# Three ways of splitting a dense block's weights, in a Perceiver layer on one core

## The diff under test

In dense blocks there is no whole unit any more: all four units are split. The last unit of each dense block (and also the second, in the last three) gets its low part from VectorE in place of GpSimd, eight steps ahead of TensorE. The plain copy of the attention output for the whole unit is gone, and its high and low parts grow from 384 to 512 columns. The first preparation covers 12 units, not 16, and buffer slots move from whole units (6 to 5) to split ones (6 to 7). Three VectorE operations on 128x1 operands that had two tensor inputs become tensor_scalar operations whose second input is a scalar column.

```diff
@@ -17,10 +17,10 @@
 EARLY_SLOTS = 3
 WT_SLOTS = 10
 TP_BANKS = 3
-WHOLE_SLOTS, TURN_SLOTS = 6, 6
-TURN_LEAD, HIGH_LEAD, LOW_LEAD = 14, 10, 9
+WHOLE_SLOTS, TURN_SLOTS = 5, 7
+TURN_LEAD, HIGH_LEAD, LOW_LEAD, DVE_LOW_LEAD = 14, 10, 9, 8
 REFILL = 12
-PREPARED = 16
+PREPARED, PREPARED_FIRST = 16, 12
...
         if kind == "ctx":
             return 0
+        if kind == "dense":
+            return 0
         return WHOLE_MOST if kind in "kv" and i == 0 else WHOLE_LEAST
 
     whole = [u % TB < whole_units(u // TB) for u in range(NU)]
+
+    dve_low = [BLOCKS[u // TB][0] == "dense" and (u % TB == TB - 1 or u % TB == 1 and u // TB >= NB - 3)
+               for u in range(NU)]
+    n_dve_low = [sum(dve_low[:u]) for u in range(NU)]
...
-        aT_full = sb("aT_full", [P, ATT_SLOTS, WHOLE_MOST, P])
-        aT_hi = sb("aT_hi", [P, ATT_SLOTS, TB - WHOLE_LEAST, P], F32R)
-        aT_lo = sb("aT_lo", [P, ATT_SLOTS, TB - WHOLE_LEAST, P], F32R)
+        aT_hi = sb("aT_hi", [P, ATT_SLOTS, TB, P], F32R)
+        aT_lo = sb("aT_lo", [P, ATT_SLOTS, TB, P], F32R)
...
-                eng.wait_ge(turned_lo_ready, n_low[u] + 1)
+                wait_low(eng, u)
+
+        def wait_low(eng, u):
+
+            if dve_low[u]:
+                eng.wait_ge(dve_lo_ready, n_dve_low[u] + 1)
+            else:
+                eng.wait_ge(turned_lo_ready, n_pool_low[u] + 1)
...
-                eng.wait_ge(turned_lo_ready, n_low[u] - TURN_SLOTS + 1)
+                wait_low(eng, split_units[n_split[u] - TURN_SLOTS])
...
-                    if not whole[u]:
+                    if not whole[u] and not dve_low[u]:
...
-            lows_to(NC + PREPARED)
+            lows_to(NC + PREPARED_FIRST)
...
-                    if whole[u]:
-                        full = aT_full[:, a, c, :]
-                    else:
-                        hi, lo = aT_hi[:, a, c - whole_units(b), :], aT_lo[:, a, c - whole_units(b), :]
+                    hi, lo = aT_hi[:, a, c, :], aT_lo[:, a, c, :]
...
-                    for t in range(w, TB):
+                    for t in range(TB):
                         if n == 0:
                             wait_unit_ready(pe, units[t])
                         hi, _, w_hi, w_lo = operands(t, s)
-                        nc.tensor.matmul(dst[:, s], hi, w_hi, start=(n == 1 and t == w), stop=False)
+                        nc.tensor.matmul(dst[:, s], hi, w_hi, start=(n == 1 and t == 0), stop=False)
                         nc.tensor.matmul(dst[:, s], hi, w_lo, start=False, stop=False)
                     if n == 0:
                         pe.wait_ge(aT_ready, NQ)
-                    for t in range(w):
-                        if n == 0:
-                            wait_unit_ready(pe, units[t])
-                        mm = nc.tensor.matmul(dst[:, s], aT_full[:, a, t, :], turned(units[t])[:, s],
-                                              start=False, stop=False)
-                        if n == 1:
-                            mm.then_inc(unit_used, 1)
-                    for t in range(w, TB):
+                    for t in range(TB):
                         _, lo, w_hi, _ = operands(t, s)
                         mm = nc.tensor.matmul(dst[:, s], lo, w_hi, start=False, stop=(t == TB - 1))
                         if n == 1:
...
-            turned_highs_to(NC + PREPARED)
+            turned_highs_to(NC + PREPARED_FIRST)
...
-                    w = whole_units(BLOCKS.index(("dense", i)))
-                    nc.scalar.activation(aT_hi[:, i % ATT_SLOTS, 0:TB - w].rearrange("p h t -> p (h t)"),
-                                         aT_out[:, w * P:], ACT.Copy).then_inc(aT_hi_ready, 1)
+                    nc.scalar.activation(aT_hi[:, i % ATT_SLOTS].rearrange("p h t -> p (h t)"),
+                                         aT_out[:], ACT.Copy).then_inc(aT_hi_ready, 1)
...
+            def turned_low(u):
+                dve.wait_ge(turned_hi_ready, n_low[u] + 1)
+                nc.vector.tensor_tensor(wt_lo[:, n_split[u] % WT_SLOTS, :], turned(u),
+                                        wt_hi[:, n_split[u] % WT_SLOTS, :].bitcast(F32),
+                                        ALU.subtract).then_inc(dve_lo_ready, 1)
...
-            turns_to(NC + PREPARED - TB)
+            turns_to(NC + PREPARED_FIRST - TB)
             dve.wait_ge(x_exp_ready, NCTX)
             link(nc.vector.tensor_reduce(x_tot[:, 0:1], x_sum[:, 0:NCTX - 1], AX_X, ALU.add))
             dve.wait_ge(x_shrink_ready, 1)
-            link(nc.vector.scalar_tensor_tensor(out=x_tot[:, 1:2], in0=x_tot[:, 0:1], scalar=x_shrink[:],
-                                                in1=x_sum[:, NCTX - 1:NCTX], op0=ALU.mult, op1=ALU.add))
+            link(nc.vector.tensor_scalar(x_tot[:, 1:2], x_tot[:, 0:1], x_shrink[:], x_sum[:, NCTX - 1:NCTX],
+                                         ALU.mult, ALU.add))
             link(nc.vector.reciprocal(x_scale[:, 1:2], x_tot[:, 1:2]))
-            link(nc.vector.tensor_tensor(x_scale[:, 0:1], x_scale[:, 1:2], x_shrink[:], ALU.mult))
-            turns_to(NC + PREPARED)
+            link(nc.vector.tensor_scalar(x_scale[:, 0:1], x_scale[:, 1:2], x_shrink[:], None, ALU.mult))
+            turns_to(NC + PREPARED_FIRST)
...
-                    link(nc.vector.tensor_tensor(row_sum[:, 1:2], x1_sum[:, 0:1], x1_sum[:, 1:2], ALU.add))
+                    link(nc.vector.tensor_scalar(row_sum[:, 1:2], x1_sum[:, 0:1], x1_sum[:, 1:2], None, ALU.add))
...
+                if step + DVE_LOW_LEAD < NU and dve_low[step + DVE_LOW_LEAD]:
+                    turned_low(step + DVE_LOW_LEAD)
...
-                    w = whole_units(BLOCKS.index(("dense", i)))
-                    nc.vector.tensor_copy(aT_full[:, a, 0:w].rearrange("p h t -> p (h t)"), aT_out[:, 0:w * P])
-                    nc.vector.tensor_tensor(aT_lo[:, a, 0:TB - w].rearrange("p h t -> p (h t)"), aT_out[:, w * P:],
-                                            aT_hi[:, a, 0:TB - w].rearrange("p h t -> p (h t)").bitcast(F32),
+                    nc.vector.tensor_tensor(aT_lo[:, a].rearrange("p h t -> p (h t)"), aT_out[:],
+                                            aT_hi[:, a].rearrange("p h t -> p (h t)").bitcast(F32),
                                             ALU.subtract).then_inc(aT_ready, 1)
```

More of the change, by code:

```diff
@@ L74, in perceiver_layer_kernel @@
     n_low = [n - NC for n in n_split]
+    n_pool_low = [n - d for n, d in zip(n_low, n_dve_low)]
     n_whole = [sum(whole[:u]) for u in range(NU)]
@@ L196, in perceiver_layer_kernel @@
         turned_lo_ready = sem("turned_lo_ready")
+        dve_lo_ready = sem("dve_lo_ready")
         unit_used = sem("unit_used")
@@ L494, in last_block @@
             def last_block(a):
-                w = whole_units(NB - 1)
                 units = [TB * (NB - 1) + t for t in range(TB)]
@@ L501, in operands @@
                     at = n_split[units[t]] % WT_SLOTS
-                    return aT_hi[:, a, t - w, :], aT_lo[:, a, t - w, :], wt_hi[:, at, s], wt_lo[:, at, s]
+                    return aT_hi[:, a, t, :], aT_lo[:, a, t, :], wt_hi[:, at, s], wt_lo[:, at, s]
                 for n, dst in enumerate((dense, dense_last)):
```

## What the kernel has to compute

```python
x = x + _L0_xattn_ref(_layernorm(x), ctx_4096)          # x 128x512, ctx 2048x512
x = x + _L0_attn_ref(_layernorm(x), w_qkv, w_dense)      # w_qkv 6144x512, w_dense 512x4096
x = x + _L0_ffn_ref(_layernorm(x), W_gate, W_up, W_down) # 1792x512, 1792x512, 512x1792
```

## Where the time went without the edit

| what | us |
|---|---|
| time, median of three runs | 158.19 |
| the profiled execution, its own time | 157.32 |
| its span | 155.5 |
| TensorE busy | 149.6 (96%) |
| VectorE busy | 101.7 (65%) |
| ScalarE busy | 96.2 (62%) |
| GpSimd busy | 75.7 (49%) |
| VectorE busy from 80 to 90, 90 to 100, 100 to 110 us | 8.28, 8.18, 8.41 of 10 |
| ScalarE busy in the same stretches | 7.03, 7.28, 8.04 of 10 |
| VectorE's tensor_scalar on 128x1 operands at 41.68 us | 0.21 |
| VectorE's product of the first hidden tile, end | 138.77 |
| first gate and up products begin on TensorE | 132.33 |
| first transposes of the hidden tile begin on TensorE | 139.23 |

### Its profile

The page is one execution under the profiler, slowest core; times in us unless marked ns, Lnnn a source line. Parts: engine busy times, 40 slices in busy tenths (PEclk is TensorE's granted clock), DMA queues, the critical chain, the costliest instruction groups (busy, mean ns, idle before and its releaser), DMA issues.

```text
span 155.5 us, 2513 instructions
## 1 busy us (share of the span) xinstructions
PE 149.6 (96%) x817; PEld 110.2 (71%) x819; DVE 101.7 (65%) x254; ACT 96.2 (62%) x220; POOL 75.7 (49%) x70
## 2 busy tenths in 40 slices
PE   6799999999999999999999999999999998999993
PEld 2598887446656768878786877778697784455992
DVE  0778779798789195797878878887843245114232
ACT  3445559925028785996959869595977111997320
POOL 2010000599618779497796969879697101000000
DMA  5999999999999999999999999999999998000002
GB/s 143 318 393 347 219 227 228 226 227 228 227 228 227 224 228 224 225 227 223 225 226 223 224 227 220 219 223 212 250 237 238 236 261 181 4 0 0 0 2 67
DMA packets 66445, 31.36 MB, mean 202 GB/s; under 512 B 23040, under 2 KB 64256, under 8 KB 66432
## 3 DMA queue, kind: packets, MB, share of 16 engines
q1 hardware_dynamic: 66288, 30.94, 98.9%
q10 hardware_dynamic: 144, 0.26, 0.5%
HBM read 25.43 MB, written 0.26 MB: 165 GB/s over the span
## 4 chain that ended last, share of the span: by engine, by line
PE 82%; issue 7%; DMA 3%; DVE 2%; POOL 2%; ACT 1%; SPq 1%; POOLq 0%; DVEq 0%
PE bank L475 11%; PE bank L490 9%; PE bank L492 9%; PE bank L491 9%; PE bank L648 8%; PE bank L425 8%; PE bank L538 7%; PE bank L590 5%; PE bank L607 4%; PE bank L381 3%; DMA raw<-in_ctx 3%; PE bank L671 2%; PE bank L669 2%; POOL wt_lo L356 2%; PE bank L409 1%
## 5 line engine op out<-in xcount | busy, mean ns | idle before, releaser
L356 POOL TENSOR_TENSOR wt_lo<-turned_split,wt_hi 128x512 fp32r<-128x512 f32 x58 | 72.9, 1289 | 33.9 <-ACT wt_hi L702 33.7
L702 ACT ACTIVATE wt_hi<-turned_split 128x512 fp32r<-128x512 f32 x58 | 34.6, 622 | 4.0 <-PE bank L486 2.8
L831 DVE STREAM_TRANSPOSE turned_split<-raw 128x512 f32<-128x512 f32 x50 | 32.7, 683 | 0.0
L490 PE MATMUL bank<-wt_hi,xT_hi 128*128 128x512 f32 x44 | 22.6, 514 | 0.0
L772 ACT ACTIVATE p_sb<-p_sb,s_negmax 128x128 f32<-128x128 f32 x32 | 12.5, 391 | 8.8 <-DVE s_negmax L951 8.8
L492 PE MATMUL bank<-wt_hi,xT_lo 128*128 128x512 f32 x44 | 17.4, 395 | 0.0
L491 PE MATMUL bank<-wt_lo,xT_hi 128*128 128x512 f32 x44 | 17.2, 392 | 0.0
L694 ACT ACTIVATE wt_hi<-bank 128x512 fp32r<-128x512 f32 x16 | 9.3, 598 | 10.6 <-PE bank L381 6.8
L475 PE MATMUL bank<-turned_whole,xT_full 128*128 128x512 f32 x28 | 14.1, 595 | 0.1
L831 DVE STREAM_TRANSPOSE turned_whole<-raw 128x512 f32<-128x512 f32 x18 | 12.2, 681 | 1.5 <-DMA raw<-in_L_attn_w_dense 1.3
L838 DVE TENSOR_TENSOR wt_lo<-bank,wt_hi 128x512 fp32r<-128x512 f32 x16 | 10.7, 686 | 3.2 <-ACT wt_hi L694 3.2
(11 more groups left out here) (136 smaller groups left out, 294.0 us busy)
## 6 DMA issues: line engine op xcount, KB each, us to landing
raw<-in_L_attn_w_qkv SPq DMA_DIRECT2D x36, 256.0 KB, 6.8
raw<-in_L_attn_w_dense SPq DMA_DIRECT2D x32, 256.0 KB, 6.9
raw<-in_ctx SPq DMA_DIRECT2D x3, 1024.0 KB, 9.8
ffn_wt<-in_L_attn_w_qkv SPq DMA_DIRECT2D x12, 256.0 KB, 6.9
raw<-in_ctx SPq DMA_DIRECT2D x4, 256.0 KB, 4.0
x_sb<-in_x ACTq DMA_DIRECT2D x1, 256.0 KB, 3.7
out<-raw SPq DMA_DIRECT2D x2, 128.0 KB, 1.8
ffn_wt<-in_L_ffn_W_gate SPq DMA_TRANSPOSE x1, 13.2
```

The lines of the kernel that those rows point to most:

```text
L356: nc.gpsimd.tensor_tensor(wt_lo[:, n_split[u] % WT_SLOTS, :], turned(u), wt_hi[:, n_split[u] % WT_SLOTS, :].bitcast(F32), ALU.subtract).th ...
L490: nc.tensor.matmul(dst[:], hi, w_hi, start=first, stop=False)
L702: nc.scalar.activation(wt_hi[:, n_split[u] % WT_SLOTS, :], turned(u), ACT.Copy).then_inc(turned_hi_ready, 1)
L831: nc.vector.transpose(turned(u).rearrange("p (j b) -> p j b", b=32), part).then_inc(unit_turned, 1)
```

## A guess before measuring

TensorE, busy without gaps in the dense blocks, was taken to set the pace. Its 1.2 us and VectorE's 0.25 us bring the feed-forward about 1.45 us earlier; down weights limit the gain to 1.3 us: 156.9 us, range 155.8 to 158.4.

## On the chip

Change in run time: +2.8%.

The changed kernel takes 162.4 us (median of six runs, 161.33 to 164.0), the kernel before 157.65 us beside it (157.14 to 158.71). The ratio is 1.0276, with a 95% interval of 1.0231 to 1.0322: slower by 2.8%. The ratio leaves out the slowest run of the changed kernel, 164.0 us.

What follows compares the result with a forecast made beforehand.

Steps and rivals of the forecast that it cites:

- The added work (a high on ScalarE, a low on VectorE per dense block) fits into their idle time: Dense blocks: a high of some 0.6 us on ScalarE and a low of some 0.7 us on VectorE fit idle time.
- Preparing 12 units moves nothing on the path: First preparation: 12 units move nothing on the path, since TensorE then set the end of the cross attention.
- Three fp32r products in place of one whole unit save 0.17 us in each of seven dense blocks: Dense blocks on TensorE: three products take 0.69 us, a whole unit 0.86; seven blocks save 1.2 us.
- The last block, said to cost the same: Last dense block, in halves: the whole unit and the split form were said to cost the same.
- A 128x1 sum as tensor_scalar saves 0.25 us on the path: VectorE's sum before the second normalization: 0.46 us becomes an estimated 0.2 us, saving 0.25 us.
- The down weights as a limit on the gain: Feed-forward: saturated transfers land at 131.44, so ScalarE's casts, begun at 132.40, can move up by only 0.96 us.
- The strongest way to the other side: VectorE and GpSimd lows delay each other; TensorE waits some 0.5 us per dense block: 160.0 us; slower by over 1%: 0.12.

## Afterwards

### Why the prediction was wrong

The prediction was 156.9 us, faster by 1.3 us; the kernel became slower, 162.4 us against 157.65.

**The main cause** is that the change puts more work into the queues of ScalarE and VectorE ahead of things that TensorE needs soon, and takes away the spare buffer slots that hid such delays. TensorE's work did not grow (149.6 us busy before and after); its waits did. The largest is for ScalarE's copy of the last query projection: TensorE's weight loads waited 2.64 us for it (its products 2.22), against 0.80 in the kernel before. With the lows of the dense blocks given back to GpSimd the kernel took 160.11 us (ratio 1.0116 where all of the change has 1.0276) and that wait was 1.90 us; with two more slots for turned units besides, 1.10 us. The stretch between the scores of the last two head groups went in these steps from 9.66 to 8.92 to 8.11 us, with 7.59 before the change. The 0.5 us that stay go with one high more, and a wider high of the attention output, on ScalarE ahead of the copy: from the first exponential to the copy it took 3.6 us in all three kernels and 3.11 before. So this stretch lost 0.74 us by the VectorE lows, 0.81 by VectorE's turns waiting for slots, and 0.5 by ScalarE's added work.

Over the whole kernel the VectorE lows are the largest part that a single edit gave back, about 1.6 of 2.8 per cent as timed. The profiles give them less, 1.42 of the 4.39 us lost between the second and the third normalization. What remains is 1.51 us between the second normalization and the first scores, and, with every dense unit split, 1.33 us between the scores of the last two head groups and 0.78 after them, less the 0.65 us gained ahead of these. No run had the splitting alone.

**"The added work (a high on ScalarE, a low on VectorE per dense block) fits into their idle time"** is the step that failed. Busy shares were the wrong measure: VectorE was 8.2 to 8.4 of 10 us busy before, and it takes its work in order. A low made eight units early, needed by nobody for a while, stood before the masked scores, which TensorE needed at once by way of the exponentials and the copy. With the VectorE lows put into the kernel before, the whole unit kept and 12 units prepared, it took 160.0 us (ratio 1.0112), against a ratio of 1.0018 with 12 prepared alone. The low was priced at 0.7 us and took 0.93 in the mean, up to 1.77 where GpSimd's low ran beside it. Splitting also used up the slots: highs 10 units ahead with 10 slots made ScalarE wait 1.85 us for TensorE's current unit, in front of the last exponentials. With 11 slots that wait was 0.23 us, and the last stretch shrank from 17.20 to 16.01 us.

**"Preparing 12 units moves nothing on the path"** was wrong in the trace and small in the time. With this part alone the kernel took 158.07 us, the kernel before 157.97; but the first projection copy came late behind four highs, at a cost of 1.12 us, of which 0.45 came back as the second normalization started earlier. In the changed kernel the cost was 1.51 us; with 16 units prepared in it, and a sixth slot for whole units, that was gone, and the time was 161.23 us where the changed kernel has 162.4. In its profile later waits took most of this back: from the second to the third normalization it needed 93.08 us, the changed kernel 93.37.

**Three fp32r products in place of one whole unit save 0.17 us in each of seven dense blocks**: right. One product kept 0.23 us from start to start. With no lows on VectorE, the stretch from the scores of the first head group to those of the seventh, with four dense blocks and no wait for a projection copy in it, took 53.22 us for 53.87, so 0.65 us less where four times 0.17 is 0.68. The last block, said to cost the same, took 3.21 us for 3.41, from its first product in halves to TensorE's next work (129.68 to 132.89, 125.50 to 128.91). In the changed kernel a late projection copy at 79 us took the gain back: that stretch took 53.90 us.

**A 128x1 sum as tensor_scalar saves 0.25 us on the path**: the operation was sized right, 0.46 us became 0.21, but in the changed kernel it moved nothing on the path. With 12 units prepared and the old form it took 0.16 us, and the second normalization started equally early, at 41.89 us against 41.93; in both kernels VectorE then waited, 0.32 and 0.26 us, for TensorE's last product of the cross attention. What made the old form long was GpSimd's low beside it, and with 12 prepared GpSimd was idle then. With 16 prepared the new form does save: it took 0.21 us while GpSimd made lows, in the changed kernel with 16 units.

**The down weights as a limit on the gain** never came up: they landed at about 132.5 us, and the casts began at 136.38 behind the late normalization.

**The strongest way to the other side**, a VectorE low slowed by GpSimd's that delays turns and softmax, named at 160.0 us, has the mechanism of the largest loss and was given too little weight. It did not come as 0.5 us in each dense block: the loss stood in two places, at 79 us and, mostly, at 113 us. The waits for slots, the loss ahead of the first scores and the clock were not in it.

The clock adds to the median. In two of the changed kernel's runs the mean granted clock was 0.989 and the spans were 160.8 and 161.0 us, in three it was 1.0 and the spans 159.5 to 159.9. In a run with 11 slots for highs and lows and the same wait the fall can be seen: near the end of 2.2 us without work TensorE's clock went from 1.00 to 0.50 for some three us and cost 1.5; the mean of that run is 0.989 too. That the runs at 0.989 fell in the same place is likely, not shown, for the profile at hand is one at 1.0. No run with the dense lows on GpSimd was below 0.997, so a part of the 1.6 per cent may be the clock's. What stays open is how the percentages of the parts add up: they were measured on different chips with intervals of up to 0.8% either way, and only the stretches of single profiles divide them further.

### What to carry to other kernels

Before work is moved to an engine with idle time, look at what stands behind the new instruction in that engine's queue, and who waits for it within the next few us; a mean of 80% busy says nothing of that. Check each lead against its number of slots: where the lead equals the slots, the producer waits for the consumer's current item and takes along all that stands behind it. A wait of 2 us on TensorE can cost more than its length.

### What the runs showed of the hardware

- TensorE's granted clock fell from 1.00 (2.4 GHz) to 0.50 (1.2 GHz) near the end of a wait of 2.21 us in one profile, and not in two others with the same wait (2.22 us in the changed kernel, 2.21 with 16 units prepared in it). The Trainium skill, page "TensorE: Matmul & The Clock Gate", section "What's actually happening", describes a clock that is full or halved by how busy TensorE has been recently, watched in windows that run on their own and are not started by the kernel. Three profiles with one length of wait and two outcomes agree with a clock that does not go by the length of the wait alone.
- A subtraction of 128x512 with both inputs in SBUF took VectorE 0.64 to 1.77 us, the three longest (1.06, 1.74 and 1.77) beside a GpSimd low. A sum of two 128x1 columns took 0.16 us with GpSimd idle and 0.46 us with it at work; as tensor_scalar it took 0.21 us in both cases.
